# Reordering TensorE's list in a two-attention, one-expert audio tower: value products in 4 visits, shift rows behind them, splits on GpSimd

## Chip, core and metric

One NeuronCore of a Trainium2 chip runs the whole batch of 64 in one launch. The metric is device time in microseconds (us) of that core. Engines: TensorE (PE, with weight loads shown apart as PEld), VectorE (DVE), ScalarE (ACT), GpSimd (POOL), and SyncE (SP), which issues every DMA.

## What is computed

Input `x` is 64 x 750 x 64; its 750 rows are three sections of 250 (origin, emap, lbp). In short:

```python
# 1: norm, then cross attention of origin with emap and with lbp; 8 heads of 8
for side in (emap, lbp):
    q = norm(origin) @ Wq.T + bq; k = norm(side) @ Wk.T + bk; v = norm(side) @ Wv.T + bv
    out += softmax(q k^T * 64**-0.5) v @ Wo.T + bo
h = out
# 2: norm, one-head self attention of 250 x 64, rows masked where q[0] or k[0] is 0
h = h + attn(norm(h))
# 3: norm, router picks one of 32 experts (64 -> 16 -> 64, relu after each layer)
h = h + expert(norm(h))
```

Every norm is (x - mean) / sqrt(var + 1e-5) over 64 columns; the first has a gain and a bias. The output is 64 x 250 x 64.

## The kernel before

A batch of 250 rows lies on 125 partitions, two rows each. Seven stages work on seven batches at a time: N (load, first norm), A (q and k projections, split into three bf16 parts, stored and loaded as stacks), B (scores for the row maxima), C (scores again with the maximum subtracted, exponentials, value products), D (output projection, second norm), E (second attention), F (third norm, router, experts, store). Iteration t works on batch t of N, t-1 of A, and so on to t-6 of F; there are 70 iterations, the middle ones in a hardware loop of three.

An iteration has 16 slots, and each engine walks through them by a list written out by hand: `iteration` in the blocks of TensorE, ScalarE, VectorE, GpSimd and SP. Each even slot is a unit, a pair of heads of one side (slots 0 to 6 side 0, slots 8 to 14 side 1). On TensorE an even slot begins with stage C's scores, `exp_pair` (L385), and stage B's scores, `max_pair` (L370); both put their two heads on two halves of the array's rows. ScalarE takes the exponentials (L642), VectorE the negated row maxima (L792). The two score banks have one buffer each, so the scores of unit u+2 wait for the reader of unit u. Behind the scores come the small groups of the other stages, each slot with its own:

- L438: q and k projections of A, in slot 0; four products of 250 columns, each in two instructions, on tiles of 64 columns. L448, L470, L495: the second attention (E). L609: turning the attention output (D), slot 5. L505: the values of A, slot 6; ScalarE copies them to `v_aug` (L683).
- `pv` (L390 to L406): value products, for a quarter g of a batch (side g // 2, four heads), `kt` 0 or 1 of the two key tiles per visit. The four heads stand on four tiles of 32 columns of the array; with f32 each product is two instructions, so a visit is eight. There are eight visits in an iteration: slots 2 and 3 (g = 3, of the batch in D), 6 and 7 (g = 0), 9 and 11 (g = 1), 13 and 15 (g = 2).
- `shift_turn` (L597, L600): turns the row maxima of a side, as three bf16 parts (high, mid, low), into rows of 24; ScalarE copies them (`shift_take`, L645), SP writes them to HBM and reads them back as rows of `q_stack` (`shift_io`, L286), and stage C's scores subtract them. Side 1's turn stands in slot 2, side 0's in slot 11. Their result shares the bank `m1` with `onT`, the projection L533 and the turned norms.
- L411 and L413, `transpose_tiles`: the norms' results turned. L533: output projection, slot 9. L517, L616: experts' one-hot and first layer; L575 and L578 the second layer (slot 13, then copied by ScalarE to `outT`), L588 its result turned (slot 14). L525 and L545: the second attention's probabilities turned and multiplied with values.

The splits of the maxima into three parts are four small operations for each side on VectorE (`split_high`, `split_rest`, `split_mid`, `split_low`, L802 to L821), in slots 0 and 8. A norm is spread over two engines: VectorE sums (L773), scales the sum to the mean (L778), sums the squares (L783) and makes the variance (L787); GpSimd subtracts the mean (`norm_center`, L1021), squares (L1025), raises the variance to -0.5 (L1030) and multiplies (L1034). GpSimd's list is: the low part of q and k (`z_low`, L1042), the first norm's centre and scale, `h1b` (L1049), the second norm's, the third norm's.

## Time and profile before

| | us |
|---|---|
| median of three runs | 1512.3 (1500.52 to 1517.18) |
| the profiled execution | 1516.72 |
| span in its profile | 1514.9 |

The profiled execution has 1.8 us around its span. A profile shows the start and the duration of each instruction; in the timeline, instructions of one kind that follow each other are merged into one row, with their count. TensorE's ends are modelled, and a group's row ends after the next one has begun. A row's last part in brackets is idle time ahead of it and what ended it.

### The profile page before, as it was taken

The numbers are of one execution on the slowest core, as the hardware profiler recorded it, in microseconds if no ns is written. First come the engines' busy times: TensorE is split into PE (matmuls) and PEld (weight loads), VectorE is DVE, ScalarE is ACT, GpSimd is POOL, SyncE is SP. The second block draws the span as 40 slices with busy tenths as digits, with TensorE's granted clock in tenths as the row PEclk, the third lists the DMA queues.
The fourth block names the chain that finished last, engine by engine and source line by source line (L and its number), as shares of the span: only waits on it lengthen the run. The fifth ranks groups of instructions, "written<-read, shape, count | busy, mean of one in ns | idle before, by whom it ended". The sixth has DMA issues, their size and how long they took to land.

```text
span 1514.9 us, 41783 instructions
## 1 busy us (share of the span) xinstructions
PE 1451.4 (96%) x14277; PEld 926.0 (61%) x14277; DVE 1178.6 (78%) x3286; ACT 1004.4 (66%) x1796; POOL 575.8 (38%) x900
## 2 busy tenths in 40 slices
PE   2789999999999999999999999999999999999996
PEld 1345666666666666666666666666666666666654
DVE  2655688888888888888888888888888888888742
ACT  1344676767777777777777777777777776767662
POOL 2222333444344444434443443344334443444221
PEclk9975899999999999999999999999999999999996
DMA  2211121222122212211221122122212221222100
GB/s 57 60 41 45 38 57 47 53 60 54 48 54 60 52 47 57 60 49 47 60 59 48 49 59 58 46 52 60 56 46 54 60 56 47 53 60 51 36 6 6
DMA packets 108041, 76.05 MB, mean 50 GB/s; under 512 B 56389, under 2 KB 107846, under 8 KB 108010
## 3 DMA queue, kind: packets, MB, share of 16 engines
q1 hardware_dynamic: 108010, 75.65, 20.4%
q8 instruction: 18, 0.29, 0.1%
q14 instruction: 13, 0.11, 0.0%
HBM read 51.52 MB, written 24.06 MB: 50 GB/s over the span
## 4 chain that ended last, share of the span: by engine, by line
issue 62%; POOL 28%; PE 5%; DMA 2%; SPq 1%; POOLq 1%; DVE 1%; ACT 0%; ACTq 0%
POOL st L1030 11%; POOL xc L1021 7%; POOL sq L1025 7%; POOL xn L1034 2%; PE o_bank L401 1%; POOL h1b L1049 1%; DMA shift_parts<-sh_rows 1%; PE exp_bank L385 1%; PE max_bank L370 1%; PE m L438 0%; POOLq L243 0%; PE m L505 0%; DMA k_parts<-z_parts 0%; POOL z_parts L1042 0%; SPq L332 0%
## 5 line engine op out<-in xcount | busy, mean ns | idle before, releaser
L792 DVE TENSOR_REDUCE neg_max<-max_bank 125x4 f32<-125x1000 f32 x512 | 612.0, 1195 | 103.8 <-PE max_bank L370 103.2
L642 ACT ACTIVATE probs<-exp_bank 125x1000 f32<-125x1000 f32 x512 | 514.2, 1004 | 129.2 <-PE exp_bank L385 121.2
L1030 POOL TENSOR_TENSOR st<-st,minus_half 125x2 f32<-125x2 f32 (+1 forms) x192 | 175.7, 915 | 503.9 <-DVE st L787 503.9
L401 PE MATMUL o_bank<-probs,v_aug 125*32 125x250 f32 x4096 | 333.7, 394 | 0.0
L385 PE MATMUL exp_bank<-q_stack,k_stack 51*125 51x250 bf16 (+1 forms) x2048 | 224.7, 299 | 10.7 <-DMA q_stack<-shift_parts 9.3
L370 PE MATMUL max_bank<-k_stack,q_stack 48*125 48x250 bf16 x2048 | 201.9, 276 | 12.4 <-DVE neg_max L792 8.3
L1042 POOL TENSOR_TENSOR z_parts<-z_rest,z_parts 128x500 bf16<-128x500 f32 x64 | 68.3, 1066 | 313.1 <-DVE z_parts L852 313.1
L385 PEld LDWEIGHTS exp_bank<-q_stack,k_stack 51*125 51x125 bf16 (+1 forms) x2048 | 99.7, 134 | 133.1 <-issue 99.1
L616 PE MATMUL m<-x_rows,w_sb 128*128 128x250 f32 x512 | 147.5, 412 | 1.5 <-ACT x_rows L701 0.8
L370 PEld LDWEIGHTS max_bank<-k_stack,q_stack 48*125 48x125 bf16 x2048 | 127.0, 138 | 17.9 <-DVE neg_max L792 12.9
L401 PEld LDWEIGHTS o_bank<-probs,v_aug 125*32 125x32 f32 x4096 | 86.2, 109 | 70.5 <-issue 46.8
L783 DVE TENSOR_REDUCE st<-sq 125x2 f32<-125x128 f32 (+1 forms) x192 | 70.9, 369 | 64.8 <-POOL sq L1025 64.8
L1034 POOL TENSOR_TENSOR xn<-xc,st 125x128 f32<-125x128 f32 (+1 forms) x192 | 104.2, 543 | 15.0
L1025 POOL TENSOR_TENSOR sq<-xc 125x128 f32<-125x128 f32 (+1 forms) x192 | 103.9, 541 | 15.1
L616 PEld LDWEIGHTS m<-x_rows,w_sb 128*128 128x128 f32 x512 | 90.2, 196 | 29.2 <-issue 20.6
L735 ACT ACTIVATE hidden<-m 128x500 f32<-128x500 f32 x128 | 75.1, 587 | 42.9 <-PE m L616 42.8
L648 ACT CAST sh_rows<-m 24x250 bf16<-24x250 f32 x128 | 44.7, 349 | 82.7 <-PE m L600 82.7
L411 PE MATMUL m<-id,xn 125*128 125x125 f32 x256 | 80.1, 313 | 8.1 <-POOL xn L1034 8.1
L413 PE MATMUL m<-id,xn 125*64 125x125 f32 x384 | 84.9, 276 | 0.0
L505 PEld LDWEIGHTS m<-w_sb,x1T 65*125 65x125 f32 x512 | 64.7, 199 | 28.6 <-issue 26.4
L411 PEld LDWEIGHTS m<-id,xn 125*128 125x128 f32 x256 | 36.3, 142 | 74.3 <-issue 67.3
L868 DVE RECIPROCAL recip<-m 125x2 f32<-125x2 f32 x64 | 10.9, 170 | 89.0 <-PE m L545 89.0
(107 smaller groups left out, 2434.2 us busy)
## 6 DMA issues: line engine op xcount, KB each, us to landing
x_in<-x SPq DMA_DIRECT2D x64, 187.5 KB
k_parts<-z_parts SPq DMA_DIRECT2D x128, 93.8 KB, 2.7
k_stack<-k_parts SPq DMA_DIRECT2D x128, 93.8 KB
k_stack<-k_parts SPq DMA_DIRECT2D x128, 62.5 KB
q_parts<-z_parts SPq DMA_DIRECT2D x64, 93.8 KB, 2.3
q_stack<-q_parts SPq DMA_DIRECT2D x128, 46.9 KB
q_stack<-shift_parts SPq DMA_DIRECT2D x256, 5.9 KB
q_stack<-q_parts SPq DMA_DIRECT2D x128, 31.2 KB
```

Source lines behind the costliest of these rows:

```text
L370: last = pe.matmul(max_bank[0:P, m, r * NT:(r + 1) * NT], q_stack[k][at:at + SHIFT, pair, r * P:(r + 1) * P], k_stack[k][at:at + SHIFT, si ...
L385: last = pe.matmul(exp_bank[0:P, m, kt * NT:(kt + 1) * NT], k_stack[k][at:at + rows, side, pair, kt * P:(kt + 1) * P], q_stack[k][at:at + ...
L401: last = pe.matmul(o_bank[32 * j:32 * j + 32, side * NT:(side + 1) * NT], v_aug[k][:, side * R + kt, head, :], probs[:, head, kt, :], star ...
L411: pe.transpose(dst[0:2 * D, 0:P], src[:, 0:2, :].rearrange("p r c -> p (r c)"), id32[0:P, 0:P])
L413: last = pe.transpose(dst[0:D, r * P:(r + 1) * P], src[:, r, :], id32[0:P, 0:P])
L616: last = pe.matmul(m0[:, ch * NT:(ch + 1) * NT], w1_sb[:, at:at + 128], x3_rows[:], start=True, stop=True)
L642: act.activation(probs[:, head:head + 2].rearrange("p h k q -> p h (k q)"), exp_bank[0:P, :, 0:R * NT], ACT.Exp, scale=SCALE).then_inc(exp ...
L792: dve.tensor_reduce(neg_max[:, side].rearrange("p r (m g) -> p m r g", g=PAIRS)[:, :, :, pair], max_bank[0:P, :, 0:R * NT].rearrange("p m ...
L1021: pool.tensor_tensor(xc[:], src, st[:, 1].unsqueeze(2).to_broadcast([P, groups, D]), ALU.add).then_inc(ln["centered"], 1)
L1025: pool.tensor_tensor(sq[:], xc[:], xc[:], ALU.mult).then_inc(ln["squared"], 1)
L1030: pool.tensor_tensor(st[:, 4], st[:, 3], minus_half[:].to_broadcast([P, groups]), ALU.pow).then_inc(ln["rstd"], 1)
L1034: pool.tensor_tensor(xn[:], xc[:], st[:, 4].unsqueeze(2).to_broadcast([P, groups, D]), ALU.mult).then_inc(ln["normed"], 1)
```

## The change

Value products are computed for both key tiles in one visit, sixteen instructions, in four visits: slot 2 (g = 3), 6 (g = 0), 8 (g = 1) and 12 (g = 2). Side 0's shift rows move from slot 11 to slot 8, straight behind that slot's value products; ScalarE's copy of them stands behind slot 8's exponentials, and the projection L533 waits for that copy in place of the other order. The experts' second layer moves from slot 13 to slot 14, and its result's turning from slot 14 to slot 15. The splits move from VectorE to GpSimd: side 1's at the head of GpSimd's list, side 0's between the first norm's centre and its scale. A norm's mean and variance are made on GpSimd too; the division by 64 of the variance is dropped, and the factor 8 that this leaves out is put into ScalarE's copies of the turned norms. The core of the diff:

```diff
 # TensorE
-            def pv(g, kt, c, k):
+            def pv(g, c, k):
...
+                for kt in range(R):
+                    for j in range(4):
...
-                if kt == R - 1:
-                    last.then_inc(pv_done[g], 1)
+                last.then_inc(pv_done[g], 1)
...
                     if slot == 2 and on("D"):
-                        pv(3, 0, d, kd)
+                        pv(3, d, kd)
...
-                    if slot == 3 and on("D"):
-                        pv(3, 1, d, kd)
...
-                    if slot in (6, 7) and on("C"):
-                        pv(0, slot - 6, c, kc)
+                    if slot in (6, 8, 12) and on("C"):
+                        pv((6, 8, 12).index(slot), c, kc)
...
+                    if slot == 8 and on("B"):
+                        wait(pe, sh_low[0], b + 1)
+                        if on("C"):
+                            wait(pe, shT_taken[1], c + 1)
+                        if on("D"):
+                            wait(pe, onT_taken, d + 1)
+                        shift_turn(0)
...
-                    if slot in (9, 11) and on("C"):
-                        pv(1, (slot - 9) // 2, c, kc)
                     if slot == 9 and on("D"):
                         wait(pe, onT_taken, d + 1)
+                        if on("B"):
+                            wait(pe, shT_taken[0], b + 1)
...
-                        if on("B"):
-                            wait(pe, sh_low[0], b + 1)
...
-                            shift_turn(0)
...
-                    if slot in (13, 15) and on("C"):
-                        pv(2, (slot - 13) // 2, c, kc)
-                    if slot == 13 and on("F"):
+                    if slot == 14 and on("F"):
                         wait(pe, relu_done[1], f + 1)
...
-                    if slot == 14 and on("F"):
-                        wait(pe, outT_taken, f + 1)
-                        pe.transpose(m0[0:P, 0:R * D], outT[:], id32[:]).then_inc(out_ready, 1)
...
+                    if slot == 15 and on("F"):
+                        wait(pe, outT_taken, f + 1)
+                        pe.transpose(m0[0:P, 0:R * D], outT[:], id32[:]).then_inc(out_ready, 1)
 # ScalarE
-                        act.copy(x3_rows[0:D], m0[0:D, 0:NT]).then_inc(x3T_taken, 1)
+                        act.activation(x3_rows[0:D], m0[0:D, 0:NT], ACT.Copy, scale=ROOT_D).then_inc(x3T_taken, 1)
...
+                    if slot == 8 and on("B"):
+                        shift_take(0, b)
...
-                    if slot == 11 and on("B"):
-                        shift_take(0, b)
 # VectorE: split_*, norm_mean and norm_var go
                 dve.wait_ge(max_scores[pair], unit_count(u, b))
+                if pair == 0:
+                    wait(dve, sh_rest1[side], b)
 # GpSimd
             def norm_center(ln, src, xc, sq, st, groups, b):
+                pool.wait_ge(ln["summed"], b + 1)
+                pool.tensor_tensor(st[:, 1], st[:, 0], minus_mean[:].to_broadcast([P, groups]),
+                                   ALU.mult).then_inc(ln["mean"], 1)
...
             def norm_scale(ln, xc, xn, st, groups, b, read):
+                pool.wait_ge(ln["sumsq"], b + 1)
+                pool.tensor_tensor(st[:, 3], st[:, 2], eps_sum[:].to_broadcast([P, groups]),
+                                   ALU.add).then_inc(ln["var"], 1)
...
+            def shift_split(side, b):
...
+                pool.wait_ge(max_done[PAIRS - 1], unit_count(side * HEADS + HEADS - 1, b))
+                wait(pool, shT_ready[side], b)
+                pool.tensor_tensor(high, nm, whole, ALU.mult).then_inc(sh_high[side], 1)
+                pool.wait_ge(sh_high[side], b + 1)
+                pool.tensor_tensor(rest, nm, high, ALU.subtract).then_inc(sh_rest1[side], 1)
+                pool.wait_ge(sh_rest1[side], b + 1)
+                pool.tensor_tensor(mid, rest, whole, ALU.mult).then_inc(sh_mid[side], 1)
+                pool.wait_ge(sh_mid[side], b + 1)
+                pool.tensor_tensor(low, rest, mid, ALU.subtract).then_inc(sh_low[side], 1)
...
+                if on("C"):
+                    shift_split(1, c)
                 if on("A"):
...
                     norm_center(ln1, x_in[:], xc1, sq1, st1, 3 * R, n)
+                if on("B"):
+                    shift_split(0, b)
+                if on("N"):
                     norm_scale(ln1, xc1, xn1, st1, 3 * R, n, xT_q_ready)
```

## Rows read from the trace of the kernel before

**Rows 1.** The page, part 1: busy time, share, instructions of each engine.

```profile
PE 1451.4 (96%) x14277; PEld 926.0 (61%) x14277; DVE 1178.6 (78%) x3286; ACT 1004.4 (66%) x1796; POOL 575.8 (38%) x900
```

**Rows 2.** Windows: stretch and its us, busy us of each engine, PEclk, DMA.

```profile
100.00:161.00 61.00, 59.13 (x339) 34.10 (x340) 31.57 (x81) 25.36 (x42) 15.14 (x22) 0.50 0.15 37
```

**Rows 3.** Timeline of TensorE's matmuls, one iteration: start, us, engine, line, operation.

```profile
799.97 1.06 PE L438 MATMUL m<-x1T,w_sb 65*64 65x250 f32 x8
...
801.80 0.38 PE L370 MATMUL max_bank<-k_stack,q_stack 48*125 48x250 bf16 x4
802.17 0.23 PE L600 MATMUL m<-id,sh_parts 125*24 125x125 bf16 x1
...
807.77 1.08 PE L505 MATMUL m<-w_sb,x1T 65*125 65x64 f32 x8
...
809.35 0.33 PE L411 MATMUL m<-id,on_sum 125*128 125x125 f32 x1
809.51 0.27 PE L413 MATMUL m<-id,on_sum 125*64 125x125 f32 x1
...
809.97 0.38 PE L370 MATMUL max_bank<-k_stack,q_stack 48*125 48x250 bf16 x4
...
811.54 0.65 PE L533 MATMUL m<-w_sb,onT 65*125 65x64 f32 x4
...
812.70 1.11 PE L616 MATMUL m<-x_rows,w_sb 128*128 128x250 f32 x4
813.74 0.63 PE L401 MATMUL o_bank<-probs,v_aug 125*32 125x250 f32 x8
814.30 1.09 PE L545 MATMUL m<-v_sb,p2T 125*125 125x65 f32 x8
815.31 0.28 PE L600 MATMUL m<-id,sh_parts 125*24 125x125 bf16 x2
...
816.10 1.11 PE L616 MATMUL m<-x_rows,w_sb 128*128 128x250 f32 x4
817.04 0.27 PE L411 MATMUL m<-id,xn 125*128 125x125 f32 x1
817.15 0.48 PE L413 MATMUL m<-id,xn 125*64 125x125 f32 x3
...
821.42 0.38 PE L370 MATMUL max_bank<-k_stack,q_stack 48*125 48x250 bf16 x4
821.73 0.85 PE L438 MATMUL m<-x1T,w_sb 65*64 65x250 f32 x6
```

**Rows 4.** Timeline of all engines: the weight loads of slot 6's value products.

```profile
807.21 0.16 PEld L401 LDWEIGHTS o_bank<-probs,v_aug 125*32 125x32 f32 x8 [0.17 <-issue]
```

**Rows 5.** Timeline of ScalarE, slots 6 to 11 of the same iteration.

```profile
808.89 0.43 ACT L683 COPY v_aug<-m 125x128 f32<-125x128 f32 x2 [0.78 <-PE m L505]
...
811.08 0.36 ACT L700 CAST one_hotT<-m 96x250 bf16<-96x250 f32 x1
...
815.71 0.36 ACT L648 CAST sh_rows<-m 24x250 bf16<-24x250 f32 x1 [1.28 <-PE m L600]
```

**Rows 6.** Lines of GpSimd by form: busy us, mean ns | idle before, its releaser.

```profile
L1030 POOL TENSOR_TENSOR st<-st,minus_half 125x2 f32<-125x2 f32 x128 | 90.5, 707 | 208.9 <-DVE st L787 208.9
...
L1034 POOL TENSOR_TENSOR xn<-xc,st 125x384 f32<-125x384 f32 x64 | 53.0, 828 | 5.0
...
L1034 POOL TENSOR_TENSOR xn<-xc,st 125x128 f32<-125x128 f32 x128 | 51.1, 400 | 10.0
```

**Rows 7.** VectorE: two timeline rows, a line by form, a source's min/median/max in ns.

```profile
808.37 1.20 DVE L792 TENSOR_REDUCE neg_max<-max_bank 125x4 f32<-125x1000 f32 x1
...
818.89 0.29 DVE L783 TENSOR_REDUCE st<-sq 125x2 f32<-125x128 f32 x1 [0.90 <-POOL sq L1025]
...
L806 DVE CAST sh_parts<-neg_max 125x16 bf16<-125x16 f32 x128 | 21.7, 169 | 0.1
...
L916 DVE TENSOR_TENSOR row_mask<-nonzero x64: 148/658/662, 109.4 to 1487.7; 125x2 f32<-125x2 f32 x64
```

More of the change, by code:

```diff
@@ L112, in audio_tower_kernel @@
         minus_half = sb("minus_half", [P, 1])
+        minus_mean = sb("minus_mean", [P, 1])
+        eps_sum = sb("eps_sum", [P, 1])
+        one = sb("one", [P, 1])
+        gain8 = sb("gain8", [D, 1])
         rank_sb = sb("rank_sb", [P, EXPERTS])
@@ L388, in exp_pair @@
                 last.then_inc(exp_scores[pair], 1)
-            def pv(g, kt, c, k):
+            def pv(g, c, k):
                 side, half = g // 2, g % 2
-                if kt == 0:
-                    wait(pe, exp_done[(4 * g + 3) % HEADS // 2], unit_count(4 * g + 3, c))
-                if kt == 0 and g == 0:
+                wait(pe, exp_done[(4 * g + 3) % HEADS // 2], unit_count(4 * g + 3, c))
+                if g == 0:
                     wait(pe, v_taken, c + 1)
                     wait(pe, o_taken, c)
-                for j in range(4):
-                    head = 4 * half + j
-                    last = pe.matmul(o_bank[32 * j:32 * j + 32, side * NT:(side + 1) * NT],
-                                     v_aug[k][:, side * R + kt, head, :], probs[:, head, kt, :],
-                                     start=(half == 0 and kt == 0), stop=(half == 1 and kt == R - 1),
-                                     skip_group_check=True)
-                if kt == R - 1:
-                    last.then_inc(pv_done[g], 1)
+                for kt in range(R):
+                    for j in range(4):
+                        head = 4 * half + j
+                        last = pe.matmul(o_bank[32 * j:32 * j + 32, side * NT:(side + 1) * NT],
+                                         v_aug[k][:, side * R + kt, head, :], probs[:, head, kt, :],
+                                         start=(half == 0 and kt == 0), stop=(half == 1 and kt == R - 1),
+                                         skip_group_check=True)
+                last.then_inc(pv_done[g], 1)
             def transpose_tiles(dst, src, n):
@@ L717, in iteration @@
                         act.activation(x1T[0:D, 1:3].rearrange("p s c -> p (s c)"), m1[0:D, 0:2 * NT], ACT.Identity,
-                                       bias=gb_sb[:, 1:2], scale=gb_sb[:, 0:1]).then_inc(xT_kv_taken, 1)
-                    if slot == 13 and on("F"):
+                                       bias=gb_sb[:, 1:2], scale=gain8[:]).then_inc(xT_kv_taken, 1)
+                    if slot == 14 and on("F"):
                         wait(act, outT_ready, f + 1)
@@ L729, in iteration @@
                         wait(act, scores2_ready, d)
-                        act.copy(x2T[0:D], m1[0:D, 0:NT]).then_inc(x2T_taken, 1)
+                        act.activation(x2T[0:D], m1[0:D, 0:NT], ACT.Copy, scale=ROOT_D).then_inc(x2T_taken, 1)
             def expert_relu(i, f):
@@ L746, in _ @@
             dve.memset(minus_half[:], -0.5).then_inc(zeros_set, 1)
+            dve.memset(minus_mean[:], -1.0 / D).then_inc(zeros_set, 1)
+            dve.memset(eps_sum[:], LN_EPS * D).then_inc(zeros_set, 1)
+            dve.memset(one[:], 1.0).then_inc(zeros_set, 1)
             dve.memset(x2T[D:D + 1], 1.0).then_inc(rows_set, 1)
@@ L885, in iteration @@
                 for slot in range(UNITS):
-                    if slot == 0 and on("C"):
-                        split_high(1, c)
-                    if slot == 8 and on("B"):
-                        split_high(0, b)
                     if slot % 2 == 0 and on("B"):
@@ L938, in iteration @@
                             norm_sumsq(ln1, sq1, st1, n)
-                    if slot == 7 and on("N"):
-                        norm_var(ln1, st1, n)
-                    if slot == 8:
-                        if on("B"):
-                            split_rest(0, b)
-                            split_mid(0, b)
                     if slot == 9:
@@ L1035, in norm_scale @@
                                    ALU.mult).then_inc(ln["normed"], 1)
+            def shift_split(side, b):
+                nm = neg_max[:, side].rearrange("p r (m g) -> p r m g", g=PAIRS)
+                rest = sh_rest[:, side].rearrange("p r (m g) -> p r m g", g=PAIRS)
+                high, mid, low = [sh_parts[:, side, :, :, i, :] for i in range(3)]
+                whole = one[:].unsqueeze(2).unsqueeze(3).to_broadcast([P, R, 2, PAIRS])
+                pool.wait_ge(max_done[PAIRS - 1], unit_count(side * HEADS + HEADS - 1, b))
[7 more added lines that the diff above has]
+                pool.tensor_tensor(low, rest, mid, ALU.subtract).then_inc(sh_low[side], 1)
             def iteration(t, k, live):
                 (n, a, b, c, d, e, f), on = batches(t, live)
+                if on("C"):
+                    shift_split(1, c)
                 if on("A"):
```

64 lines of the change are left out of this document (9 added, 55 removed).

## The prediction

> **What bounds the kernel now.** I read the page's busy line first, then the windows, then one iteration in the timeline, engine by engine. TensorE's matmuls are busy 1451.4 of 1514.9 us, the other engines 78% at most [rows 1]. The reader should distrust that 96% until the timeline shows what is behind it: from one visit of L438 (799.97) to the next (821.73) lie 21.76 us, and in that stretch each TensorE group begins before the modelled end of the one ahead of it, with one exception, the shift rows of slot 2 [rows 3]. So a steady iteration lasts as long as TensorE's own list, and shortening that list shortens the time until another engine is late.
>
> What in the list can be shortened shows in how groups join. The L616 group at 816.10 (1.11 long) is followed at 817.04 by a group that also uses the full array: 0.17 before its end. The same group at 812.70 is followed at 813.74 by value products (four tiles of 32 columns): 0.07 before its end. So a change of tile shape costs 0.10 us on the way in, and more on the way out: L411 to L413 takes 0.16 behind value products (809.35 to 809.51) and 0.11 behind L616 (817.04 to 817.15) [rows 3]. The iteration has eight value-product visits, each with a shape change on both sides.
>
> One stretch is apart: from 100 to 161 us the granted clock is 0.50, the lower of its levels [rows 2]. The runs shown spread from 1500.5 to 1517.2, and such stretches can do that; I assume that it stays.
>
> **Merged visits.** A visit of eight instructions (two rounds of four tiles) takes 0.56 (813.74 to 814.30), two take 1.12. A visit of sixteen has four rounds of 250 columns, as L438 has, whose 1.06 less the usual 0.07 is 0.99 [rows 3]. Each merge gives 0.13, four give 0.52. From both sides: nothing, if every round paid its change of shape (1.12), and 0.26 if a visit were its rounds alone, four of 0.215 ((0.99 - 0.56) / 2).
>
> The profile shows all eight weight loads of a visit done within 0.16 us, while matmuls of that visit run for 0.63 [rows 4]: loads go beside products of the same rows of the array. The Trainium skill, TensorE: Matmul & The Clock Gate, Part 3, The mechanism, says otherwise: a weight load overlaps running matmuls only where their row groups differ. By that rule a merged visit would last some 1.2 us and lose 0.07 each time; the measurement decides here, and I keep a small chance for it below.
>
> **Joints.** With visits gone from slots 7, 9, 11 and 15, four pairs of full-array groups meet directly: L505–L411, L525–L533, L616–L545, L413–L411. Each gains 0.10 at its start and 0.05 in its first products, say 0.14; four give 0.56. The visits taken from slots 3 and 13 leave a change of shape in place, because row-tiled scores follow; L575 behind slot 14's scores has as many changes as before.
>
> **Shift rows.** Side 0's rows stand alone in slot 11 now: 0.28 less 0.07 is 0.21. Behind value products they have the same tile width; two products of 125 columns are about 0.11 (bounds 0 to 0.21). Gain 0.10. Side 1's rows start 0.37 after slot 2's scores started (801.80 to 802.17); scores take 0.31 elsewhere (809.97 to what follows; estimate 0.38 less 0.07), so 0.06 was a wait for the last split. With what follows it, where `z_rest` is hardly in time, I take 0.10 [rows 3].
>
> TensorE's list thus becomes shorter by 0.52 + 0.56 + 0.10 + 0.10 = 1.28 us.
>
> **What is late next.** First ScalarE at L533. The projection now shares its bank with side 0's shift rows and waits for their copy, and that copy stands behind slot 8's exponentials. ScalarE starts `v_aug` when L505 ends (808.89, its idle time ended by L505) and reaches the copy behind slot 8's exponentials at 811.08, without another wait; a shift copy takes 0.36, less the overlap about 0.34, and a signal some 0.06. From L505's start (807.77) that is 3.71 [rows 3, 5]. TensorE covered the same way in 3.77 (807.77 to 811.54); now it is 3.77 - 1.12 + 0.99 - 0.14 - 0.09 + 0.11 = 3.52. It stalls 0.19, call it 0.20, and all that is queued behind L533 on TensorE, slot 10's scores first, with it. L588 behind ScalarE's copy of `outT` may cost 0.02. Net: 1.28 - 0.20 - 0.02 = 1.06 us an iteration.
>
> Second, GpSimd's splits ahead of those rows. No 125x16 operation of GpSimd is in the trace. Its products take 0.400 at 128 elements and 0.828 at 384, a slope of 1.67 ns; 16 elements extrapolate to 0.21. An upper bound is the 0.40 itself, an eighth of the size; the far row is the power, 0.707 at two elements [rows 6]. I take 0.21, as the same operation. A dependent one starts 0.08 later (idle 5.0 us over 64). Four of length d need 0.07 + 4(d + 0.08) + 0.06 = 0.45 + 4d, 1.29 us, from the end of slot 6's maximum. That end is 809.57 now (808.37 + 1.20). VectorE's part before it shrinks by some 0.2 (four small operations of 0.17, half of it overlapped, leave the queue ahead of `z_rest`, which also waits for ScalarE) and by some 0.2 more if `row_mask` is released: it takes 658 ns in the median but 148 at least [rows 7], which I read as a wait for GpSimd's centring that runs then, and the new mean delays that centring. So the maximum ends at 809.17 to 809.37. TensorE reaches the rows at 809.97 - 0.26 (two merges) - 0.14 - 0.10 + 0.31 + 0.99 = 810.77, up to 1.6 after it: slack 0.1 to 0.3, no stall at d = 0.21. A delay s at the rows only costs what is over 0.16, as L533 waits for ScalarE anyway.
>
> The Trainium skill, GPSIMD Engine Reference, 4.1 Engine selection, keeps two-input elementwise work on VectorE, as GpSimd is about 2x slower. The split copy takes 169 ns on VectorE [rows 7]; doubled, an estimate from that page, it is 0.34, and by it the gain would fall by 0.14 an iteration, some 9 us.
>
> Third, the third norm's chain. It runs L545, second norm's scale, third norm's centre on GpSimd, sum of squares on VectorE (818.89), then slot 14's maximum, which the next iteration's first scores wait for. The added variance runs in the place of VectorE's; the added mean delays everything by 0.21 + 0.08 = 0.29. The sum of squares ends 818.89 + 0.29 + 0.29 = 819.47, the maximum 1.20 later less 0.08 at 820.59, the scores can go some 0.15 later at 820.74: 6.44 after L545's start (814.30). TensorE needed 7.12 (to 821.42) and now 7.12 - 0.21 - 1.12 + 0.99 - 0.14 = 6.64 [rows 3, 7]. Slack 0.20: the cover holds, at d = 0.40 it is short by 0.20.
>
> The rest I cost at nothing. VectorE loses fourteen small operations, which matter only as above; the maxima of slots 0 and 8 newly wait for a split that is half an iteration old. First norm: its power starts some 0.3 us later, but its transposes come 4 us behind it. Scaling by eight rides on copies that are there already. SP's queue holds shift rows behind the stack loads and the x load; its DMAs for side 0 now find their rows waiting, a microsecond or more before they did, and are needed an iteration's start later. GpSimd's queue: z_low stands behind side 1's splits, which end about 0.9 us into an iteration, two before `z_mid`; everything behind side 0's splits waits up to 1.2 us and has the slack named.
>
> **Sum.** Stages ramp up and down, so I count 62 iterations' worth: 62 x 1.06 = 66 us. From the profiled execution's 1516.7 that makes 1451; it ran 4.4 us above the median of the runs, so against 1512.3 it is 1446.
>
> **Rivals.** (1) GpSimd's small operations cost what its 128-element ones do, d = 0.40: s = 0.45 + 1.60 - 1.6 = 0.45, of which 0.29 counts, and 0.20 at slot 14: net 0.57, 62 x 0.57 = 35, about 1477. For it: such durations are mostly start-up, and these have four dimensions and a bf16 result. Against: the two rows lie on a line.
>
> (2) The change does not do what it says: shape costs are paid by round or by first weight load, so neither merges nor joints give anything. Then the shift rows' 0.20 is left, 12 us: 1500. Against it the two ways in which L616 is followed. The weight-load rule above would land beside it.
>
> (3) Slower: the four serial splits stall TensorE at side 0's shift rows in slot 8. They cost by start-up, as the power at two elements does, d = 0.71. s = 0.45 + 2.84 - 1.6 = 1.69, of which 1.53 counts; slot 14 adds 2 x 0.5 - 0.2 = 0.8; net 1.06 - 2.33 = -1.27, or +79 us: 1591. By both places the loss is 6d - 1.9, so it decides from d = 0.50 on. Against it: only the power has such rows, and its 156 ns per element are its own.
>
> **How the numbers follow.** My forecast 0.73, rival 1 0.12, rival 2 0.07, rival 3 0.08. The forecast's own range is 1428 (no stall at L533, 12 us, and a shorter slow-clock stretch) to 1464; the range reaches on to rival 1 with some spread, 1482. About 1% is what a measurement of this kernel can tell from no change. Faster 0.85, within 1% 0.07, slower 0.08.
>
> **What would show it.** Right: L438 to L438 about 20.7 us; visits of sixteen near 0.99; 125x16 operations on GpSimd near 0.21; L533 0.2 later than its list and ScalarE's shift copy just ahead of it; `row_mask` shorter. Wrong: TensorE idle ahead of side 0's shift rows with GpSimd as releaser (1, 3); visits of 1.1 or more, or groups still 0.07 before the end where a visit left (2); first scores waiting for slot 14's maximum (the third norm's chain); more or fewer slow-clock slices moves the total without moving the period.

## The result, and the profile after

| | before | after |
|---|---|---|
| median of the runs, us | 1512.55 (1500.52 to 1517.18, 4 runs) | 1468.22 (1462.29 to 1475.18, 4 runs) |
| profiled execution, us (span) | 1516.72 (1514.9) | 1475.18 (1473.4) |
| mean steady iteration, us | 21.75 | 21.10 |

The ratio is 0.972, with a 95% interval of 0.9649 to 0.9792: faster, by 44 us where 66 were forecast. The time lies in the predicted range, 22 us above the predicted value. "Mean steady iteration" is, here and below, the mean distance between the starts of successive visits of the q and k projections (L438 before, L442 after) in the timeline of the profiled execution, over the 35 to 39 visits that start between 400 and 1200 us. It is free of the ramps and of the stretches at the lower clock; 62 x 0.65 = 40 us account for most of the 41.5 between the two profiled executions. One kernel below was profiled twice and gave 20.80 and 20.77, so a difference of 0.03 says nothing. Ratios and their intervals are always to the kernel before, run on the same chip.

First the page of the changed kernel, busy time and granted clock:

```profile
PE 1384.7 (94%) x14277; PEld 966.8 (66%) x14277; DVE 1060.4 (72%) x2394; ACT 980.6 (67%) x1796; POOL 762.3 (52%) x1796
PEclk9977979999999999999999999999999999999996
```

Against [rows 1], TensorE has lost 67 us of busy time, nearly the forecast, but its share has fallen too: it now waits. The windows show that the lower clock level has not gone, it is in two stretches now:

```profile
102.00:132.00 30.00, 29.20 (x182) 18.62 (x184) 14.34 (x29) 11.51 (x19) 9.93 (x22) 0.50 0.16 38
132.00:180.00 48.00, 43.98 (x472) 30.61 (x468) 34.65 (x76) 33.13 (x61) 25.77 (x62) 1.00 0.21 51
181.00:203.00 22.00, 22.00 (x135) 15.12 (x135) 11.16 (x25) 9.35 (x19) 7.49 (x15) 0.50 0.22 52
```

52 us at 0.50 here, 61 in [rows 2]. That is not where the difference from the forecast is.

TensorE's timeline, one iteration of the changed kernel (it answers to [rows 3]):

```profile
801.59 1.06 PE L442 MATMUL m<-x1T,w_sb 65*64 65x250 f32 x8
...
803.42 0.38 PE L375 MATMUL max_bank<-k_stack,q_stack 48*125 48x250 bf16 x4
803.73 0.23 PE L600 MATMUL m<-id,sh_parts 125*24 125x125 bf16 x1
...
808.59 1.05 PE L406 MATMUL o_bank<-probs,v_aug 125*32 125x250 f32 x16
809.58 1.08 PE L507 MATMUL m<-w_sb,x1T 65*125 65x64 f32 x8
...
812.25 0.27 PE L600 MATMUL m<-id,sh_parts 125*24 125x125 bf16 x2
812.46 0.28 PE L526 MATMUL m<-id,one_hot 125*128 125x125 bf16 x2
812.58 0.65 PE L534 MATMUL m<-id,p 125*125 125x125 f32 x4
813.37 0.62 PE L542 MATMUL m<-w_sb,onT 65*125 65x64 f32 x4
813.91 0.43 PE L390 MATMUL exp_bank<-q_stack,k_stack 54*125 54x250 bf16 x4
...
814.49 1.11 PE L616 MATMUL m<-x_rows,w_sb 128*128 128x250 f32 x4
815.43 0.98 PE L554 MATMUL m<-v_sb,p2T 125*125 125x65 f32 x8
...
821.50 0.31 PE L595 MATMUL m<-id,outT 128*125 128x128 f32 x1
822.00 0.43 PE L390 MATMUL exp_bank<-q_stack,k_stack 51*125 51x250 bf16 x4 [0.18 <-DMA q_stack<-shift_parts]
822.26 0.38 PE L375 MATMUL max_bank<-k_stack,q_stack 48*125 48x250 bf16 x4
822.57 1.06 PE L442 MATMUL m<-x1T,w_sb 65*64 65x250 f32 x8
```

What the list itself does is as forecast. A visit of sixteen takes 0.99 start to start (808.59 to 809.58). L616 joins L554 after 0.94, 0.17 before its end, where it took 1.04 into value products. The shift rows of slot 2 start 0.31 behind the scores, the wait there is gone. But there are gaps. L534 ends at 813.23 and L542 starts at 813.37, 0.79 behind L534 where 0.49 would do: a stall of 0.30. ScalarE's row just ahead of it:

```profile
812.88 0.34 ACT L648 CAST sh_rows<-m 24x250 bf16<-24x250 f32 x1
```

The copy ends at 813.22, and L542 starts 0.15 later. At the end of the iteration the first scores start 0.50 behind L595, where 0.24 is free of waits (the least in this trace), with the shift rows' DMA named. SP's timeline in the same iteration, the x load, the store of side 0's rows and the loads:

```profile
815.71 0.29 SPq L304 DMA_DIRECT2D x_in<-x  x1
816.05 0.55 SPq L296 DMA_DIRECT2D shift_parts<-sh_rows  x1
820.12 0.56 SPq L301 DMA_DIRECT2D q_stack<-shift_parts  x2
```

From the store to the loads that wait for it are 4.07 us (3.6 to 4.15 in the steady iterations, median 3.9). ScalarE had the rows ready at 813.22; SP came to the store 2.8 us later, behind its stack loads and straight behind the x load. Where no DMA is late, the projections wait for `y_sb`, which VectorE computes from L595's result: from the maxima's scores to the projections are 0.31 above, where the DMA was late, and 0.42 in the mean. VectorE's row:

```profile
821.95 0.29 DVE L924 SCALAR_TENSOR_TENSOR y_sb<-m,h 125x128 f32<-125x128 f32 x1 [0.34 <-PE m L595]
```

Last, GpSimd's new operations by form, and VectorE's `row_mask` (minimum, median, maximum in ns), answering to [rows 6, 7]:

```profile
L1000 POOL TENSOR_TENSOR sh_parts<-sh_rest,sh_parts 125x16 bf16<-125x16 f32 x128 | 28.4, 222 | 10.0
...
L994 POOL TENSOR_TENSOR sh_parts<-neg_max,one 125x16 bf16<-125x16 f32 x128 | 27.7, 217 | 231.8 <-DVE neg_max L789 229.8
L977 POOL TENSOR_TENSOR st<-st,eps_sum 125x2 f32<-125x2 f32 x128 | 25.1, 196 | 129.1 <-DVE st L782 129.1
```

```profile
L875 DVE TENSOR_TENSOR row_mask<-nonzero x64: 149/151/772, 111.1 to 1445.7; 125x2 f32<-125x2 f32 x64
```

### The profile page after: what moved, and what is told of

Same layout as the page of the kernel before. It is cut to its first block, busy times and chain, and to the rows that moved or that the text cites. A ratio compares the mean times of both kernels' runs of the same rounds, so it can differ in the third digit from the quotient of the medians.

```text
span 1473.4 us, 42051 instructions
## 1 busy us (share of the span) xinstructions
PE 1384.7 (94%) x14277; PEld 966.8 (66%) x14277; DVE 1060.4 (72%) x2394; ACT 980.6 (67%) x1796; POOL 762.3 (52%) x1796
## 4 chain that ended last, share of the span: by engine, by line
PE 51%; DMA 22%; SPq 15%; issue 7%; ACT 2%; POOL 1%; DVE 1%; ACTq 0%; POOLq 0%; DVEq 0%
DMA shift_parts<-sh_rows 12%; PE o_bank L406 9%; PE exp_bank L390 7%; DMA k_parts<-z_parts 6%; SPq L337 5%; SPq L335 5%; PE m L616 5%; PE max_bank L375 5%; PE m L442 4%; DMA q_stack<-shift_parts 3%; PE m L452 2%; PE m L507 2%; PE m L575 2%; PE m L554 2%; PE m L497 2%
## 5 line engine op out<-in xcount | busy, mean ns | idle before, releaser
L406 PE MATMUL o_bank<-probs,v_aug 125*32 125x250 f32 x4096 | 282.4, 390 | 0.0
L390 PE MATMUL exp_bank<-q_stack,k_stack 51*125 51x250 bf16 (+1 forms) x2048 | 224.3, 298 | 24.2 <-DMA q_stack<-shift_parts 18.9
L406 PEld LDWEIGHTS o_bank<-probs,v_aug 125*32 125x32 f32 x4096 | 121.2, 111 | 69.8 <-issue 36.7
L616 PE MATMUL m<-x_rows,w_sb 128*128 128x250 f32 x512 | 146.6, 410 | 1.5 <-ACT x_rows L703 0.8
L994 POOL TENSOR_TENSOR sh_parts<-neg_max,one 125x16 bf16<-125x16 f32 x128 | 27.7, 217 | 231.8 <-DVE neg_max L789 229.8
L616 PEld LDWEIGHTS m<-x_rows,w_sb 128*128 128x128 f32 x512 | 89.3, 194 | 43.3 <-issue 34.9
L977 POOL TENSOR_TENSOR st<-st,eps_sum 125x2 f32<-125x2 f32 (+1 forms) x192 | 38.1, 199 | 130.4 <-DVE st L782 130.4
L683 ACT COPY v_aug<-m 125x128 f32<-125x128 f32 x128 | 27.9, 270 | 90.9 <-PE m L507 90.9
L415 PE MATMUL m<-id,xn 125*128 125x125 f32 x256 | 75.1, 306 | 10.2 <-POOL xn L984 10.2
L507 PEld LDWEIGHTS m<-w_sb,x1T 65*125 65x125 f32 x512 | 64.7, 199 | 28.6 <-issue 26.4
L417 PE MATMUL m<-id,xn 125*64 125x125 f32 x384 | 81.7, 277 | 0.0
## 6 DMA issues: line engine op xcount, KB each, us to landing
q_stack<-q_parts SPq DMA_DIRECT2D x128, 31.2 KB
```

The lines of the kernel that those rows point to most:

```text
L390: last = pe.matmul(exp_bank[0:P, m, kt * NT:(kt + 1) * NT], k_stack[k][at:at + rows, side, pair, kt * P:(kt + 1) * P], q_stack[k][at:at + ...
L406: last = pe.matmul(o_bank[32 * j:32 * j + 32, side * NT:(side + 1) * NT], v_aug[k][:, side * R + kt, head, :], probs[:, head, kt, :], star ...
L417: last = pe.transpose(dst[0:D, r * P:(r + 1) * P], src[:, r, :], id32[0:P, 0:P])
L507: last = pe.matmul(m0[0:P, j * D:(j + 1) * D], x1T[:, 1 + j // R, (j % R) * P:(j % R + 1) * P], weight("v1"), start=True, stop=True)
L616: last = pe.matmul(m0[:, ch * NT:(ch + 1) * NT], w1_sb[:, at:at + 128], x3_rows[:], start=True, stop=True)
```

## The experiments

Theory A at the start: the list is as short as forecast, and the missing 0.41 us of an iteration is given back in three waits, at the projection L542, for `y_sb`, and for the shift rows that come through SP's queue. The rivals: one of the three alone, the turn of the hardware loop, or the splits' move. All mean iterations are those of the profiled executions.

### SP: side 0's store ahead of the x load

```diff
+                if on("B"):
+                    shift_store(0, b)
                 if on("N") and not (isinstance(n, int) and n + 1 == BATCH):
                     wait(sp, ln1["centered"], n + 1)
                     load_x(n + 1)
                 if on("B"):
-                    shift_io(0, b, (k - 2) % BUFS)
+                    shift_load(0, b, (k - 2) % BUFS)
```

> SP issues side 0's shift store ahead of the x load, its two loads behind it; nothing else changes. The changed kernel's iteration lasts 21.10 us in the mean (20.90, 21.28 and 21.07 in turn), and slot 0's first scores start 0.21 us late in the mean. Theory A (the shift rows come late because their store queues behind the 187.5 KB x load: 4.07 us from the store's issue to the loads' issue, 2.4 before the change): the store lands in 2.4 us or less, the scores' wait goes, the long turn of 21.28 falls to about 21.0, the mean to 20.95, and 64 x 0.15 = 9 us go: about 1459. Theory B (what is left over the forecast's 20.68 is the wait of the q and k projections for y_sb and ScalarE's copy ahead of the output projection alone): mean stays at 21.1, 1468.

1455.11 us (1451.57 to 1456.95, 4 runs), ratio 0.9638 [0.9584, 0.9693]. SP's timeline:

```profile
817.51 0.29 SPq L293 DMA_DIRECT2D shift_parts<-sh_rows  x1
818.05 0.29 SPq L303 DMA_DIRECT2D x_in<-x  x1
819.29 0.55 SPq L300 DMA_DIRECT2D q_stack<-shift_parts  x2
```

The loads now follow the store after 1.78 us instead of 4.07. The mean iteration is 21.05, only 0.05 less; it is regular now (20.90, 21.18, 21.07 in turn). So most of the DMA's lateness lay in the shadow of other waits. The total fell by more than 62 x 0.05 = 3 us. The rest lies outside the steady iterations: the first eight distances between visits add up to 171.5 us here and to 188.9 in the changed kernel's profiled execution, which has the second stretch at 0.50; the mean granted clock is 0.979 here and 0.971 there.

### The projections no longer wait for y_sb

```diff
-                        wait(pe, y_ready, f)
...
-                        dve.scalar_tensor_tensor(out=y_sb[:].rearrange("p r c -> p (r c)"), in0=m0[0:P, 0:R * D], scalar=0.0,
-                                                 in1=h2[(k - 6) % BUFS][:].rearrange("p r c -> p (r c)"),
-                                                 op0=ALU.max, op1=ALU.add).then_inc(y_ready, 1)
+                        dve.tensor_copy(y_sb[:].rearrange("p r c -> p (r c)"),
+                                        h2[(k - 6) % BUFS][:].rearrange("p r c -> p (r c)")).then_inc(y_ready, 1)
```

> VectorE stores h2 alone as y (the expert's part is left out of the output), so that y_sb doesn't read the bank m0, and slot 0's q and k projections don't wait for it; all of TensorE's work stays. In the changed kernel these projections start 0.49 us behind the maxima's scores in the short turns, where 0.31 is their own time. Theory B: they start 0.31 behind them everywhere, 0.18 to 0.32 us go from each turn, mean 20.8 us, some 19 us less: about 1450. Theory A: the shift rows' cycle through SP (store of side 1's rows in slot 2, its loads, the q and k parts, twelve stack loads, the x load, side 0's store and loads, first scores, slot 2 again) lasts 21.0 us by itself; the wait moves to slot 0's first scores and the mean stays at 20.95 to 21.05.

1467.74 us, one run; mean iteration 20.96, 0.14 less. From the maxima's scores to the projections are 0.32 us in the mean where they were 0.42, so that wait is gone. The first scores' wait for the shift rows did not grow in its place (24 waits, 17.8 us, against 28 and 18.9). The number lies in theory A's band, at its edge, but not by A's mechanism, in which the wait moves to the first scores. The expectation of the last experiment, which says that it moved, misreads this run.

### The projection a slot later

On TensorE and VectorE, the output projection (L542) and what takes its result stand in slot 10, behind that slot's scores and maximum.

```diff
-                    if slot == 9 and on("D"):
+                    if slot == 10 and on("D"):
                         wait(pe, onT_taken, d + 1)
...
-                    if slot == 9:
+                    if slot == 10:
                         if on("D"):
                             take_h1(d)
```

> The output projection moves from slot 9 behind slot 10's scores, VectorE's reading of it behind slot 10's maximum. In the changed kernel TensorE stands 0.30 us ahead of it, waiting for ScalarE's copy of side 0's shift rows (0.20 forecast). That wait goes in either theory. Theory A (the cycle through SP, which doesn't pass this projection, bounds at 21.0): the scores of slot 0 wait 0.3 us longer, mean 20.95 to 21.05. Theory B (TensorE's list with its waits bounds): mean 20.8, 1449.

1455.69 us, one run; mean iteration 21.00, 0.10 less. The stall at the projection is gone, but the wait of the first scores for the shift rows' DMA grew (45 waits, 25.8 us, against 28 and 18.9 after the change).

### The store first and the projection later, together

Both edits from above.

> Store ahead of the x load and the output projection behind slot 10's scores together. Theory A: with the cycle through SP some 1.7 us shorter the projection's 0.30 shows in the period: mean 20.65 (20.6 in short turns, the wait for y_sb stays), 64 x 0.45 = 29 us: about 1440. Theory B: the store gives nothing, mean 20.8, 1449.

1446.07 us (1441.39 to 1448.87, 4 runs), ratio 0.9579 [0.9523, 0.9636]; mean iteration 20.77. Alone the edits gave 0.05 and 0.10, together 0.33. Two waits in a row cover each other: TensorE's stall at the projection gives the DMA time, and while the DMA is late, a stall ahead of it costs nothing. Neither could be sized by removing it alone.

### The splits back on VectorE, in the new order

```diff
+                    if slot == 0 and on("C"):
+                        shift_split(1, c)
+                    if slot == 8 and on("B"):
+                        shift_split(0, b)
```

with `shift_split` in VectorE's block, as `tensor_copy` and `tensor_tensor`, and taken out of GpSimd's.

> The changed kernel with its splits back on VectorE, four small operations in a row ahead of the maxima of slots 0 and 8; TensorE's new order, the norms' means and variances on GpSimd stay. What the move of the splits is worth in the new order: theory A (it is needed, as VectorE reaches side 0's splits only behind slot 6's maximum, the one-hot rows and the first norm's sum of squares): the splits end about 0.8 + 0.3 us later than GpSimd's, near 11.1 us of the iteration where TensorE wants the rows at 10.67, so 0.25 to 0.45 us of new stall ahead of them and ahead of the output projection: 21.35 to 21.5 us an iteration against 21.10. Rival (TensorE's list and the cycle through SP bound, VectorE has time): 21.1.

1461.93 us, one run; mean iteration 21.12, 0.02 more than the changed kernel. The rival's number was right, but it does not show that the engine is of no matter, since other waits cover it. In the timeline, slot 4's scores and what follows them take 0.12 us longer and side 0's rows start another 0.12 later; in return the way from L534 to L542 falls from 0.78 to 0.65 and the way from L595 to the next projections from 1.19 to 1.09.

### Only the splits, means and variances moved, TensorE's order as before

> The kernel before with the move of splits, means and variances to GpSimd alone; TensorE's list stays in its old order with eight visits. Theory (TensorE's list bounds before, so freeing VectorE gives only the wait ahead of slot 2's shift rows): 21.65 to 21.70 us an iteration against 21.75. Rival (VectorE was co-bound through its in-order maxima): under 21.5.

1498.40 us, one run; mean iteration 21.66 in every turn, 0.10 less than before the change, as the theory said. It is the slot-2 wait, and it is all that this part of the change gives.

### Side 0's shift rows back in slot 11

```diff
-                    if slot == 8 and on("B"):
-                        wait(pe, sh_low[0], b + 1)
...
-                        shift_turn(0)
...
-                        if on("B"):
-                            wait(pe, shT_taken[0], b + 1)
...
+                        if on("B"):
+                            wait(pe, sh_low[0], b + 1)
...
+                            shift_turn(0)
```

and ScalarE's `shift_take(0, b)` from slot 8 to slot 11.

> The changed kernel with side 0's shift rows and ScalarE's copy of them back in slot 11, so that the output projection doesn't wait for that copy. TensorE's list gets 0.11 longer (0.20 alone, 0.09 behind value products) and loses the 0.30 stall: theory A (list plus SP's cycle): the list alone would give 20.9; the store goes out 0.6 us later behind the same x load, so slot 0's first scores keep a wait: 20.95 to 21.1, that is, the move of the rows gave nothing. Rival (the move of the rows was worth its 0.10 or more): 21.2 or more.

1442.51 us, one run; mean iteration 20.80. That is better than either theory had it: the rows' move did not give 0.10, it cost 0.30. Then the same kernel again:

> The changed kernel with the shift rows of side 0 (TensorE's turn and ScalarE's copy) back in slot 11, everything else as changed; a second look with an interval. Theory A (moving the rows behind the value products cost 0.29 us an iteration, the stall at the output projection above all): 1438-1450 us, mean iteration 20.75-20.85 us, 18-30 us less than the changed kernel. Rival B (the single 1442.5 us was a lucky look, since fewer iterations at half clock stood in it): 1455-1468 us with the same 20.8 us in the middle.

1447.32 us (1444.81 to 1451.57, 4 runs), ratio 0.9607 [0.9545, 0.9669]; mean iteration 20.77. Theory A: the time was no accident.

### Six iterations in a trip of the hardware loop

As the store first and the projection later, with a loop of six:

```diff
-            trips = (BATCH - fill) // BUFS
+            step = 2 * BUFS
+            trips = (BATCH - fill) // step
...
-            with loop(fill, fill + trips * BUFS - (BUFS - 1), BUFS) as t:
-                for k in range(BUFS):
-                    iteration(t + k, k, STAGES)
+            with loop(fill, fill + trips * step - (step - 1), step) as t:
+                for i in range(step):
+                    iteration(t + i, i % BUFS, STAGES)
```

> Store ahead of the x load and the output projection behind slot 10's scores, as before (20.59, 20.73 to 20.80 and 20.75 to 20.96 us in turn, mean 20.77, 1446 us), with six iterations in a trip of the hardware loop in place of three. Theory C (with the shift rows in time, what is left of the long third turn is the loop's jump: in the run with the store first, its first scores start 0.28 us late and the maxima's scores another 0.14, with no DMA named, where the loop turns, in every third iteration): half of these late starts go, the mean falls by 0.05 to 0.08 us, some 3 to 5 us: about 1442. Rival (they come from something that a batch number or a buffer does every third time): the same three lengths, 1446.

1531.32 us (1514.73 to 1545.98, 7 runs), ratio 1.013 [1.0078, 1.0181]: 1.3% slower than before the change. Four of a trip's six iterations are 20.59 us, and the long third iteration is gone from there, so what was in it does belong to the turn of the loop. But the turn itself became far dearer. TensorE's timeline around one turn:

```profile
248.43 0.32 PE L598 MATMUL m<-id,outT 128*125 128x128 f32 x1
252.43 0.67 PE L393 MATMUL exp_bank<-q_stack,k_stack 51*125 51x250 bf16 x4 [3.68 <-issue]
255.67 0.68 PE L378 MATMUL max_bank<-k_stack,q_stack 48*125 48x250 bf16 x4 [2.56 <-issue]
```

TensorE stands still for 3.68 and 2.56 us and waits for nothing that the profile shows. The list of waits has this stall 8 times at each place, and the window behind the turn has the lower clock:

```profile
PE exp_bank L393 <- issue: 28.4, 8, 3.8
PE max_bank L378 <- issue: 21.3, 8, 3.1
```

```profile
252.00:278.00 26.00, 23.01 (x140) 14.34 (x142) 11.15 (x24) 9.56 (x19) 6.09 (x11) 0.50 0.16 37
```

So each turn is paid twice: 6.2 us of standing still, then a stretch at the lower level; the iteration with the turn takes 26.9 to 27.6 us and the one behind it 23.5 to 31.2. What TensorE waits for is in the page's queues:

```profile
q8 instruction: 133, 2.18, 0.6%
```

The kernels with a loop of three have 18 packets and 0.29 MB in this row, and with the two edits and a loop of three none of them falls between 190 and 1325 us. The 115 packets more are some 14 for each of the eight trips: with six iterations in the loop, instructions are fetched anew on every trip; with three they are not. The packets' own times in the trace tie them to the stalls: at each of the eight turns one packet comes within the first stall and one ends within the second (here 249.43 and 252.79, of 1.26 and 1.08 us).

The Trainium skill, Runtime: NRT & Kernel Launch, Instruction fetch mechanics, says that a taken branch to a target outside the buffered pages must first fetch it, and gives TensorE's buffer as 2048 instructions. The trace agrees, as far as two sizes can tell: by the busy line of the profile's page TensorE has 2 x 14277 / 64 = 446 matmuls and loads in an iteration, 1338 in a loop of three and 2677 in one of six.

### Rows in slot 11 and the store first

> The changed kernel with the shift rows of side 0 back in slot 11 and, on SP, side 0's store issued ahead of the next input's load (the two edits that helped alone, together). Theory A (the shift rows' way through SP's queue still holds some of the first scores of slot 0: 15 waits, 11.9 us with the rows in slot 11): those waits go, the mean iteration falls from 20.80 to 20.65-20.72 us, and the time is 1435-1440 us. Rival B (what is left at slot 0 is the value products' and y_sb's side of the iteration and the loop's turn, and the DMA wait lies in their shadow): 20.78-20.82 us, 1441-1445 us, the same as the rows in slot 11 alone.

1443.88 us (1440.63 to 1446.81, 6 runs), ratio 0.9574 [0.9527, 0.9621]; mean iteration 20.81. Rival B: the two edits don't add up, with the rows in slot 11 the DMA is no longer what TensorE waits for. Two lines of TensorE's waits:

```profile
PE exp_bank L392 <- DMA q_stack<-shift_parts: 6.0, 6, 3.3
...
PE m L444 <- DVE y_sb L924: 4.3, 18, 0.5
```

It, the rows in slot 11 alone, and the store first with the projection later are alike (1443.9, 1447.3, 1446.1, with intervals that overlap), and each ratio lies below the changed kernel's interval, which starts at 0.9649 (the widest of the three intervals reaches to 0.9669).

### Value products again in eight visits

The last kernel (rows in slot 11, store first), with `pv` as before the change and its visits in slots 2, 3, 6, 7, 9, 11, 13, 15.

```diff
-                    if slot in (6, 8, 12) and on("C"):
-                        pv((6, 8, 12).index(slot), c, kc)
+                    if slot in (6, 7) and on("C"):
+                        pv(0, slot - 6, c, kc)
...
+                    if slot in (9, 11) and on("C"):
+                        pv(1, (slot - 9) // 2, c, kc)
...
+                    if slot in (13, 15) and on("C"):
+                        pv(2, (slot - 13) // 2, c, kc)
```

> As e9 (rows in slot 11, store first), with the value products again in eight visits of eight matmuls, at the slots where they stood before the change. Theory A (the merged visits are what the gain comes from: 16 matmuls take 0.98 us start to start where two visits of 8 take 0.56 each, 0.135 us saved per visit): the mean iteration is 0.50-0.58 us longer than e9's, 21.2-21.3 us, and the time 1468-1476 us. Rival B (part of what the visits save is lost again in waits at the iteration's end, for y_sb and the shift rows, which longer visits would fill): only 0.15-0.35 us longer, 20.85-21.05 us, 1446-1458 us.

1504.92 us, one run, beside 1503.54 for the kernel before on the same chip; mean iteration 21.84, 1.03 more than with four visits. Neither expectation had the size, because theory A counted the visits and forgot the joints, which come back with them. The timeline shows both:

```profile
795.24 0.65 PE L532 MATMUL m<-id,p 125*125 125x125 f32 x4
795.82 0.63 PE L408 MATMUL o_bank<-probs,v_aug 125*32 125x250 f32 x8
796.38 0.65 PE L540 MATMUL m<-w_sb,onT 65*125 65x64 f32 x4
796.96 0.43 PE L392 MATMUL exp_bank<-q_stack,k_stack 54*125 54x250 bf16 x4
```

The same place with four visits:

```profile
787.08 0.65 PE L529 MATMUL m<-id,p 125*125 125x125 f32 x4
787.57 0.55 PE L535 MATMUL m<-w_sb,onT 65*125 65x64 f32 x4
788.05 0.43 PE L392 MATMUL exp_bank<-q_stack,k_stack 54*125 54x250 bf16 x4
```

The visit is 0.56, twice that against 0.98 is 0.14 a pair, 0.54 for four. The second attention's turn takes 0.58 and the projection 0.58, which take 0.49 and 0.48 when they meet directly: 0.19 for that pair. The other three, measured the same way as means over the steady iterations, give 0.14 (L512 to L418), 0.19 (L623 and L552) and 0.11 (the turned norms at the iteration's end): 0.64 altogether, with the first. Visits and joints thus give 1.18, where the iteration grew by 1.03. Four visits have some small new waits, in slots 4 and 8 (0.05), and a later end of the iteration. With eight visits the first scores start 0.20 behind L602 at the turn of the loop, as elsewhere:

```profile
849.58 0.28 PE L602 MATMUL m<-id,outT 128*125 128x128 f32 x1
849.78 0.43 PE L392 MATMUL exp_bank<-q_stack,k_stack 51*125 51x250 bf16 x4
```

With four visits they start 0.54 behind the same transpose there and mostly 0.24 elsewhere.

### As before that, with no wait for y_sb

Rows in slot 11 and the store first, with the edit that keeps `y_sb` from the expert layer's result.

> As e9, but y is h2 alone: VectorE copies h2 to y_sb and reads nothing of the expert layer, so the expert part is left out of the output, and the query and key projections no longer wait for y_sb. Theory A (with the output turn moved last, TensorE waits for y_sb before the projections: max scores to projections 0.45 us where 0.31 is their own time): 0.10-0.16 us less an iteration than e9, 20.5-20.6 us, 1428-1433 us. Rival B (the first scores' wait for the shift rows comes in its place, as it did when the same was left out of the changed kernel): within 0.05 us of e9.

1429.71 us, one run; mean iteration 20.65, 0.15 less: theory A. What is left is in its timeline, at a turn of the loop and one iteration on:

```profile
745.84 0.31 PE L593 MATMUL m<-id,outT 128*125 128x128 f32 x1
746.36 0.43 PE L392 MATMUL exp_bank<-q_stack,k_stack 51*125 51x250 bf16 x4 [0.21 <-issue]
746.73 0.43 PE L377 MATMUL max_bank<-k_stack,q_stack 48*125 48x250 bf16 x4
747.09 0.64 PE L443 MATMUL m<-x1T,w_sb 65*64 65x250 f32 x4
...
766.78 0.31 PE L593 MATMUL m<-id,outT 128*125 128x128 f32 x1
767.02 0.43 PE L392 MATMUL exp_bank<-q_stack,k_stack 51*125 51x250 bf16 x4
767.28 0.38 PE L377 MATMUL max_bank<-k_stack,q_stack 48*125 48x250 bf16 x4
767.59 0.43 PE L443 MATMUL m<-x1T,w_sb 65*64 65x250 f32 x2
```

From L593 to L443 1.25 us at the turn and 0.81 elsewhere; iterations of 20.91 at the turn and of 20.48 to 20.50 in most others. The turn costs 0.42, 0.14 an iteration.

## Why the prediction was right, and where its terms were off

The time lies in the range and the bound was read rightly, but the sum was not: of 1.06 us an iteration 0.65 came. The runs form a chain from the kernel before to the changed one in which each step makes few edits, so the change falls into parts (in us an iteration, + is slower):

| step | from, to (mean iteration) | measured | forecast |
|---|---|---|---|
| splits, means, variances to GpSimd (slot-2 wait) | 21.75, 21.66 | -0.10 | -0.10 |
| second expert layer to slot 14, its result's turn last (with the store first) | 21.66, 21.84 | +0.18 | +0.02 |
| four visits, with the joints | 21.84, 20.81 | -1.03 | -1.08 |
| shift rows to slot 8 | 20.81, 21.05 | +0.24 | +0.10 |
| the store behind the x load again | 21.05, 21.10 | +0.05 | 0 |
| sum | | -0.66 | -1.06 |

**Merged visits and joints: right.** Forecast 0.52 and 0.56, measured 0.54 and 0.64: two of the four joints gave 0.19, since the first products behind a visit cost up to 0.10 and not 0.05. This carries the whole gain: with eight visits, what is left of the change (the rows in slot 11) has an iteration 0.08 longer than the kernel before. Rival 2 is out. The Trainium skill's rule on weight loads (TensorE: Matmul & The Clock Gate, Part 3, The mechanism), which would have made a visit some 1.2, is not borne out here: it is 0.98.

**GpSimd: right.** 217 and 222 ns where 0.21 was forecast, so rivals 1 and 3 are out; the splits end (811.94) 0.3 ahead of the rows in slot 8, and no product of TensorE waits for them. The Trainium skill's factor of 2 (GPSIMD Engine Reference, 4.1 Engine selection) is 1.3 here, 217 against the 169 of [rows 7] (there a one-input copy; the two-input subtraction is 222 against 172). `row_mask` is released as forecast (151). The third norm's cover holds: away from the loop's turn the first scores start 0.24 behind L593 in the last experiment, with no wait. One reading of the prediction was loose: in [rows 3] side 1's rows, its one exception, start 0.01 ahead of the modelled end too; they are 0.06 late without being behind that end.

**The stall at L533 (L542): mis-sized.** Forecast 0.20, from a path of 3.71 over ScalarE against 3.52 over TensorE. TensorE's path came out as forecast. ScalarE's copy ends 3.64 after L507's start, but its signal takes 0.15 instead of "some 0.06". The stall is 0.30, and the projection behind it takes 0.55 where it takes 0.48 behind another full-array group, since it no longer overlaps with one. Against 0.12 gained on the rows themselves (0.21 down to 0.09: the rows take 0.21 as before, but start 0.87 behind the visit's start, where another group starts after 0.98) the move costs 0.24: "Gain 0.10" was right for the rows alone, and the move was still a loss, as the sum had it, at more than twice the size.

**"L588 behind ScalarE's copy of `outT` may cost 0.02": the step that failed.** ScalarE's copy is not late (L595 starts 0.11 after its predecessor). What is late is what comes after: L595 was moved to the end of the list, the projections of the next iteration use the same bank and wait for `y_sb`, and that chain (0.14 to 0.25 from L595's end to VectorE's start, 0.29 for `y_sb`, 0.25 to TensorE's start) is longer than the two groups of scores between them. I followed what L588 waits for and not who waits for it. The wait is worth 0.14 in the changed kernel, 0.15 in the last experiment, and it is the whole of the 0.18 in the second row: the lists of those two kernels are equally long up to the first scores (21.08), and from the maxima's scores to the projections are 0.31 in one and 0.49 in the other.

At the end of the iteration the loop's turn also comes to light, 0.14 an iteration by the last experiment. It does not come with the transpose's place alone. With eight visits L602 stands last too, and the first scores are as early at the turn as elsewhere (0.20); that kernel's unequal iterations (21.72, 21.84, 21.96) come from the wait for `y_sb`. ScalarE's copy of `outT` ends 0.82 ahead of the transpose there, 0.11 with four visits. Whether that is the reason was not tried.

**"SP's queue … its DMAs for side 0 now find their rows waiting … and are needed an iteration's start later", at nothing: failed in its reason, small in its price.** The rows do wait, but the store then goes out straight behind the x load and takes 4.07 us to come back instead of 2.40 (816.09 to 818.49 in SP's timeline before). 0.05 by itself; beside the stall at L542 it hides the gain of curing that, as the pair of experiments shows.

**Sum.** The table's differences, 0.05 + 0.16 + 0.14 + 0.05, are the 0.40 that is missing, 25 us over 62 iterations. By the timelines of the kernel before and the changed one they split otherwise: visits and joints gave 0.10 more than forecast, the rows with L542 lost 0.15 more, and the end of the iteration lost 0.36 more (from L595 to the projections are 1.19 in the mean and 0.81 without a wait, a loss of 0.38 for which 0.02 was forecast). The time is 4 us outside the forecast's own range (to 1464); the wider range held it because it reached on to rival 1, though that is not what happened: that the range held is luck.

The best kernels here, with the rows left in slot 11, run at 1444 to 1447 us: 0.957 to 0.961 of the kernel before.

## What to carry to other kernels

When a list written out by hand is the bound, groups of one tile shape belong together: each change of shape and each split visit had its price in the timeline, and the two were forecast at 1.08 and took 1.18 off the list. For each step that moves, ask not only what it waits for but who reads and overwrites its result, on every engine, around the end of the loop too. And don't size two waits that follow each other by removing one at a time: here 0.05 and 0.10 alone were 0.33 together.

## What was not expected of the hardware

A small store issued straight behind a large load on the same queue came back after 4.07 us, and ahead of it after 1.78. In between it goes by the distance: 1.1 us behind the load it was 3.0 in the median (rows in slot 11), 1.9 behind it 2.3 (the kernel before), and with no large load near 1.32. A loop body of six iterations made TensorE stand still for 6.2 us at each turn, with instruction packets up from 18 to 133, and run at the lower clock level behind it; a body of three has a turn of 0.42. And the signal from ScalarE's copy to TensorE's start took 0.15 us, that from VectorE's `y_sb` to TensorE mostly 0.25, where I had read some 0.06 from groups that did not really wait.
